# A small vision tower on one core: a bias row loaded with the pixels, mixes ahead of the router, one store on a second queue

## The chip, the cores and the metric

The kernel runs on 1 core of one Trainium2 chip. The metric is the device time of one execution in microseconds: 106.41 us is the median of 3 runs of the kernel before (106.28 to 106.49). The profiled execution took 106.1 us, of which the profile's span covers 103.8 us; 2.3 us lie around it.

## The reference

16 images of 3 x 96 x 96 become 576 tokens of 192 features, then one block of attention by long convolution, then a mixture of experts, everything in float32:

```python
h = patches @ tok_W.T + tok_b                       # 16x16 patches, 36 tokens an image
x = layernorm(h)
proj = x @ w_in + b_in                              # 768 columns: x_proj, z, v1, v2
conv = depthwise_conv(x_proj, filter over positions)
y = conv * v1 * v2 * silu(z) + short_conv(x)        # short_conv: 3 taps
h = h + y @ w_out + b_out
x = layernorm(h)
gates = top 2 of softmax(x @ router_w + router_b)   # 8 experts
h = h + sum_e gates[e] * (gelu(x @ w1[e] + b1[e]) @ w2[e] + b2[e])
```

## The kernel before, in words

Every engine has its own queue of instructions, written out by hand in the order in which they run; semaphores tie the queues together. There is no planner: an instruction that waits holds back all that stands behind it on its engine. Tokens lie in five tiles of 128 (the last has 64).

**Loads.** SyncE (SP) issues the pixels `x_s` tile by tile, the projection weights `win_s` ahead of the last pixel tile, then constants (`pk65`, `pk108`), then six pieces of w1 and six of w2. ScalarE's queue issues the embedding weights. GpSimd (POOL) issues two small loads, the second being the projection's bias row `binx` (L426). That row goes into partition 72 of `xp_s`, which is a view into the memory of `win_s` (L173): so POOL waits until the weights there have been split (`win_lo`) before it issues.

**Attention half.** Products in float32 are made from high and low parts (`xth`, `xtl`, `win_h`, `win_l`), five matrix products for each (`five`, L938). TensorE (PE) runs `project(p)` for four pairs of image groups; ScalarE copies each from the PSUM bank to `xp_s` (L537); `forward(p)` (L1014) transforms 73 rows, 72 tokens and the bias row, and VectorE (DVE) multiplies by the filter's spectrum (L694). `forward(0)` waits for the first copy (`px_ev`), the bias row (`ld_binx`), `pk108` and the spectrum. `inverse` (L1043) transforms back, `mix(h, k)` (L728) multiplies by the gates, `add_short(h, k)` (L735) adds the three-tap convolution, which POOL and ScalarE have prepared, and `merge(t)` (L1061, L1062) applies the output weights. `merge(2)` to `merge(4)` wait for the last `add_short` of the second half of the images.

**Router.** `logits(0)` on PE (L1072 to L1075) is the last thing ahead of the experts. On DVE `logits(0)` (L759 to L776) takes it out of PSUM, finds the two best of eight and leaves the differences `dl`; POOL raises e to them (`exponentials`, L401), and `gate_values` on DVE makes the gates.

**Experts.** 36 steps, 18 hidden blocks for each of two groups of tiles, (0, 1) and (2, 3, 4). PE does `up(i)` (L947), ScalarE `gelu(i)` (L589) and, two steps on, `high(i)` (L603); DVE does `low(i)` (L824), and PE five steps on the second product `down(u)` (L1145 to L1154) for pairs of steps; DVE's `take` (L836) adds it, weighted, to `h2_s`. Between these steps tiles 2 to 4 go through their merge (step 4), norm and transposition: on PE `transpose(1, t)` (L990), on ScalarE `cut_tile` (L475), on DVE `cut(1, t)` (L666), at steps 11 to 13. The transposition of tile 4 uses the PSUM bank of tile 2 and waits for `cut(1, 2)`. POOL makes low parts of w1 (L363, L365) and of w2 (L372) in between.

**Stores.** SP issues five stores (L342), each when `take` of the last unit has finished its tile. In the second group the tiles end in the order 4, 2, 3.

Of the kernel before, what the change touches and what calls it, by code (L numbers as in the profile page):

```python
# [36 lines left out]
D = 192  # L37
# [6 lines left out]
KP = PIX // 128  # L44
PAIRS = IMAGES // 2
# [63 lines left out]
def build(nc, xt, tokw, win, binx, rows128, rows65, rows108, late128, b2, w1, w2, c_sel, out):  # L109
# [3 lines left out]
    with ctx:  # L113
# [56 lines left out]
        spec_s = sb("spec_s", [PF, 2, D])  # L170


        xp_s = win_s[:PTOK + 1, :, :].rearrange("p a n -> p (a n)").rearrange("p (g d) -> p g d", d=D)  # L173
        p_s = [x_s[:PF, n * PAIRS * D:(n + 1) * PAIRS * D].rearrange("p (g d) -> p g d", d=D) for n in range(2)]
        zs_a = sb("zs_a", [DA, 2, HALF])
        zs_b = sb("zs_b", [128, 2, HALF])
# [75 lines left out]
        def taken_by(u):  # L252

            return sum(len(CHUNKS[v // UNITS]) for v in range(u + 1))

        def tile_order(c):

            return CHUNKS[c][-1:] + CHUNKS[c][:-1] if c else CHUNKS[c]

        def unit_bank(u, t):  # L260

            if stacks(t):
                return bank[4 + u % 2], 0
            if u == 2 * UNITS - 1 and t == CHUNKS[-1][1]:
                return bank[3], 0
            return bank[u % 2], (t - CHUNKS[u // UNITS][0]) * D
# [46 lines left out]
        @block.sync  # L313
        def _(sp):
            def load_x(t):
                s, n = TT[t]
                c = slice(KP * s, KP * (s + n))
                sp.dma_start(x_s[:, c], xt[:, c]).then_inc(ld_x[t], 16)

            for k in range(len(FIRST) - 1):  # L320
                c = slice(FIRST[k] * 128, FIRST[k + 1] * 128)
                sp.dma_start(x_s[:, c], xt[:, c]).then_inc(ld_x0[k], 16)
            load_x(1)
            load_x(2)
            load_x(3)
            sp.dma_start(win_s[:, :, :], win).then_inc(ld_win, 16)
            load_x(4)
            sp.dma_start(pk65[:, :], rows65).then_inc(ld_65, 16)
            sp.dma_start(pk108[:, :], rows108).then_inc(ld_108, 16)
            for q in range(2):  # L330
                sp.dma_start(stage[:, q, :], w1[:, q, :]).then_inc(ld_w1[q], 16)
            sp.dma_start(pkl[:, :], late128).then_inc(ld_late, 16)
            sp.dma_start(b2_s[:, :], b2).then_inc(ld_b2, 16)
            for q in range(2, PIECES):
                sp.dma_start(stage[:, q, :], w1[:, q, :]).then_inc(ld_w1[q], 16)
            for q in range(PIECES):
                sp.dma_start(stage2[:, q, :], w2[:, q, :]).then_inc(ld_w2[q], 16)
            for c in range(len(CHUNKS)):
                for k, t in enumerate(tile_order(c)):
                    s, n = TT[t]  # L340
                    sp.wait_ge(taken, taken_by((c + 1) * UNITS - 2) + k + 1)
                    sp.dma_start(out[s:s + n, :], h2_s[:n, t, :]).then_inc(stored, 16)  # L342
            sp.wait_ge(stored, 16 * NT)

        @block.gpsimd
        def _(pool):
# [75 lines left out]
            g.tensor_copy(w1_h[:, :, :W1P], piece1(0)).then_inc(w1_first, 1)  # L422
            pool.wait_ge(powers_set, 1)
            inverse_deviation(0, 3)
            pool.wait_ge(win_lo, 2)
            pool.dma_start(xp_s[PTOK:PTOK + 1, :, :], binx.partition_broadcast(PAIRS).rearrange("(o g) d -> o g d", o=1)).then_inc(ld_binx, 16)  # L426
            inverse_deviation(0, 4)
            pool.wait_ge(xn_ready[0], 2 * NT)
            low_w1(0)
# [17 lines left out]
        def _(act):  # L447
# [76 lines left out]
            def normalise(t):  # L524

                rows = TT[t][1]
                act.wait_ge(nb_ready, t + 1)
                nc.scalar.activation(xn[:rows, t, :DA], h2_s[:rows, t, :DA], ACT.Identity, bias=nb[:rows, t:t + 1],
                                     scale=rs[1][:rows, t:t + 1]).then_inc(xn_ready[1], 1)
                nc.scalar.activation(xn[:rows, t, DA:].rearrange("p (a d) -> p a d", a=2),  # L530
                                     h2_s[:rows, t:t + 1, DA:].broadcast_to([rows, 2, DB]), ACT.Identity,
                                     bias=nb[:rows, t:t + 1], scale=rs[1][:rows, t:t + 1]).then_inc(xn_ready[1], 1)
# [72 lines left out]
            for i in range(NS + HIGH_LAG):  # L605
                if i < NS:
                    gelu(i)
                if i >= HIGH_LAG:
                    high(i - HIGH_LAG)
                if i in W2_STEPS:  # L610
                    high_w2(W2_STEPS[i])
                if i - TR2_LAG in LN2_STEPS:
                    t = LN2_STEPS[i - TR2_LAG]
                    cut_tile(1, t, tr2_done, TR2_BANK[t])
                if i - NORM_LAG in LN2_STEPS:
                    normalise(LN2_STEPS[i - NORM_LAG])

        @block.vector
        def _(dve):
# [48 lines left out]
            def low_w2(q):  # L668
                dve.wait_ge(w2_hi, q + 1)
                c = slice(q * W2P, (q + 1) * W2P)  # L670
                v.tensor_tensor(w2_hl[:, c, 1, :], piece2(q), w2_hl[:, c, 0, :].bitcast(f32), ALU.subtract).then_inc(w2_lo[q], 1)
# [72 lines left out]
            def logits(c):  # L744

                ts = CHUNKS[c]
                n, w = len(ts), slice(ts[0], ts[-1] + 1)
                dve.wait_ge(lg_set, 1)
                dve.wait_ge(rt_done, c + 1)
                dve.wait_ge(ld_128, 16)  # L750
                groups = ((128, ts),) if c == 0 else ((128, ts[:-1]), (TT[-1][1], ts[-1:]))
                for part in range(2):
                    for k, (rows, tiles) in enumerate(groups):
                        g, m = slice(tiles[0], tiles[-1] + 1), len(tiles)
                        src = bank[5][:rows, :2 * E * NT].rearrange("p (t a e) -> p t a e", a=2, e=E)[:, g, part]
                        other = lg[:rows, g, :] if part else rb_s[:rows, None, :].broadcast_to([rows, m, E])
                        if part:
                            dve.wait_ge(lg_ev[c], k + 1)
                        v.tensor_tensor(lg[:rows, g, :], src, other, ALU.add).then_inc(lg_ev[c], 1)  # L759
                dve.wait_ge(lg_ev[c], 2 * len(groups))  # L760
                for t in ts:
                    v.max(mx[:, t, :], lg[:, t, :]).then_inc(mx_ready, 1)
                dve.wait_ge(mx_ready, ts[-1] + 1)
                v.tensor_tensor(dl[:, w, :], lg[:, w, :], mx[:, w, 0:1].broadcast_to([128, n, E]), ALU.subtract).then_inc(dl_ready, 1)  # L764

                for t in ts:
                    last = v.max_index(ix[:, t, :], mx[:, t, :], lg[:, t, :])
                last.then_inc(ix_ready, 1)
                dve.wait_ge(ix_ready, 2 * c + 1)
                v.tensor_copy(ixf[:, w, :], ix[:, w, 0:2]).then_inc(ix_ready, 1)  # L770
                dve.wait_ge(ix_ready, 2 * c + 2)
                iota = iota_s[:, None, :].broadcast_to([128, n, E])
                v.tensor_tensor(m1[:, w, :], iota, ixf[:, w, 0:1].broadcast_to([128, n, E]), ALU.is_equal).then_inc(best, 1)
                v.tensor_tensor(m2[:, w, :], iota, ixf[:, w, 1:2].broadcast_to([128, n, E]), ALU.is_equal).then_inc(best, 1)
                dve.wait_ge(best, 4 * c + 2)
                v.tensor_tensor(mk[:, w, :], m1[:, w, :], m2[:, w, :], ALU.add).then_inc(best, 1)  # L776
# [123 lines left out]
            cut(1, 1)  # L900
            second_gate_a(1)
            second_gate_b(1)
            logits(0)
            mix(1, 1)
            mix(1, 0)
            add_short(1, 1)
            add_short(1, 0)

            for i in range(NS + TAKE_LAG):
                if i < NS and rest_of(i) is not None:  # L910
                    weigh(i)
                if i in LOW_STEPS:
                    low_w2(LOW_STEPS[i])
                if 1 <= i <= NS:
                    low(i - 1)
                if i - TR2_LAG in LN2_STEPS:
                    cut(1, LN2_STEPS[i - TR2_LAG])
                if i == MERGE_STEP - 1:
                    residual(2)
                    residual(3)  # L920
                    residual(4)
                    gate_values(0)
                if i in LN2_STEPS:
                    stats(1, (LN2_STEPS[i],), h2_s)
                if i + 1 in GATE_STEPS:
                    gates_down(GATE_STEPS[i + 1])
                if i == ROUTE_STEP - 1:
                    logits(1)
                if i == ROUTE_STEP + 4:
                    gate_values(1)  # L930
                if i >= TAKE_LAG and (i - TAKE_LAG) % 2 == 1:
                    take((i - TAKE_LAG) // 2)
# [392 lines left out]
```

## Time and profile before

| | us |
|---|---|
| median of 3 runs | 106.41 |
| profiled execution | 106.1 |
| its span | 103.8 |
| PE busy in the span (matmuls) | 97.5 (94%) |
| PEld busy (weight loads) | 89.8 (86%) |
| DVE busy | 79.1 (76%) |
| ACT busy | 60.6 (58%) |
| POOL busy | 37.2 (36%) |
| DMA rate in the load phase (slices of 2.6 us) | 338 to 407 GB/s |

How to read it: busy shares are averages over the whole span. Matmuls overlap in the pipeline and their ends are modelled, so that a gap on PE shows as a gap between the starts of weight loads (PEld) too, and best there. In a timeline row the first number is the start in us from the span's start, the second the time covered, then engine, line, operation, tile written and tiles read, and in brackets the idle time before it with what ended it. The granted TensorE clock is full (1.00) throughout.

### The profile page before, as it was taken

How to read it: one execution, taken by the hardware profiler on the slowest of the kernel's cores; microseconds unless marked ns; L12 is line 12 of the kernel's file. 1: busy time of each engine (PE TensorE's matmuls, PEld its weight loads, DVE VectorE, ACT ScalarE, POOL GpSimd, SP SyncE). 2: the span in 40 equal slices, each digit the busy share in tenths (PEclk: the TensorE clock that was granted, in tenths of full speed). 3: DMA queues.
4: the chain of work that ended last, by engine and by line, in shares of the span. 5: the costliest groups of instructions: out<-in, count | busy, mean ns of one | idle time of the engine just before them, and what ended most of it. 6: DMA issues, size and time to landing. Idle time of an engine off the chain costs nothing. (4 is left out here: it accounts for less than half of the span.)

```text
span 103.8 us, 2182 instructions
## 1 busy us (share of the span) xinstructions
PE 97.5 (94%) x742; PEld 89.8 (86%) x742; DVE 79.1 (76%) x252; ACT 60.6 (58%) x142; POOL 37.2 (36%) x50
## 2 busy tenths in 40 slices
PE   5999999979999999989999899999999999999970
PEld 2499977868988998868999799999999999999960
DVE  3018899739699957999997696795987878978990
ACT  1301696795888879935789935545546543665100
POOL 7100045478179789999363000491000000000000
PEclk9999999999999999999999999999999999999999
DMA  2999999980000000000000000000020000000003
GB/s 26 399 401 407 338 379 399 394 311 12 0 3 9 0 0 0 0 0 0 6 0 0 0 0 6 3 0 0 0 76 6 0 0 0 3 0 6 0 0 95
DMA packets 4304, 8.52 MB, mean 82 GB/s; under 512 B 529, under 2 KB 1990, under 8 KB 4294
## 3 DMA queue, kind: packets, MB, share of 16 engines
q1 hardware_dynamic: 3798, 7.58, 20.3%
q10 hardware_dynamic: 432, 0.79, 2.0%
q8 instruction: 6, 0.10, 0.4%
q0 software_dynamic: 64, 0.02, 0.1%
q14 instruction: 4, 0.03, 0.1%
HBM read 7.94 MB, written 0.44 MB: 81 GB/s over the span
## 5 line engine op out<-in xcount | busy, mean ns | idle before, releaser
L589 ACT ACTIVATE x_s<-bank,pk 128x256 f32<-128x256 f32 (+1 forms) x36 | 17.9, 498 | 21.1 <-PE bank L947 21.0
L947 PE MATMUL bank<-xth,w_h 128*128 128x256 f32 (+1 forms) x72 | 22.0, 311 | 0.1
L824 DVE TENSOR_TENSOR gmhl<-x_s,gmhl 128x256 fp32r<-128x256 f32 (+1 forms) x54 | 17.3, 353 | 6.1 <-ACT gmhl L603 5.9
L1146 PE MATMUL bank<-w_hl,gmhl 128*128 128x192 f32 (+1 forms) x74 | 20.3, 274 | 0.0
L1147 PE MATMUL bank<-w_hl,gmhl 128*128 128x192 f32 (+1 forms) x74 | 20.2, 274 | 0.0
L1145 PE MATMUL bank<-w_hl,gmhl 128*128 128x192 f32 (+1 forms) x74 | 20.2, 273 | 0.0
L947 PE MATMUL bank<-xtl,w_h 128*128 128x256 f32 (+1 forms) x72 | 20.1, 294 | 0.0
L836 DVE SCALAR_TENSOR_TENSOR h_s<-bank,gt,h_s 128x192 f32<-128x192 f32 (+1 forms) x47 | 17.3, 408 | 0.4
L603 ACT ACTIVATE gmhl<-x_s 128x256 fp32r<-128x256 f32 (+1 forms) x36 | 15.5, 437 | 0.0
L947 PEld LDWEIGHTS bank<-xth,w_h 128*128 128x128 f32 x72 | 13.6, 189 | 0.9 <-ACT x_s L589 0.5
L1145 PEld LDWEIGHTS bank<-w_hl,gmhl 128*128 128x128 f32 (+1 forms) x74 | 14.1, 190 | 0.2 <-issue 0.2
L1147 PEld LDWEIGHTS bank<-w_hl,gmhl 128*128 128x128 f32 (+1 forms) x74 | 14.1, 190 | 0.0
L1146 PEld LDWEIGHTS bank<-w_hl,gmhl 128*128 128x128 f32 (+1 forms) x74 | 14.1, 190 | 0.0
L947 PEld LDWEIGHTS bank<-xtl,w_h 128*128 128x128 f32 x72 | 13.5, 188 | 0.0
L401 POOL TENSOR_TENSOR ex<-euler,dl 128x16 f32<-128x16 f32 (+1 forms) x2 | 7.1, 3562 | 10.9 <-DVE dl L764 10.9
L971 PE MATMUL bank<-tokw_s,x_s 128*128 128x192 f32 (+1 forms) x60 | 11.0, 341 | 0.0
L971 PEld LDWEIGHTS bank<-tokw_s,x_s 128*128 128x128 f32 (+1 forms) x60 | 9.9, 190 | 1.1 <-DMA x_s<-xt 0.6
L947 PE MATMUL bank<-xth,w_l 128*128 128x256 f32 (+1 forms) x36 | 10.6, 295 | 0.0
L947 PE MATMUL bank<-xth,win_h 128*128 128x288 f32 (+1 forms) x20 | 7.0, 353 | 0.0
L947 PEld LDWEIGHTS bank<-xth,w_l 128*128 128x128 f32 x36 | 6.8, 190 | 0.0
L389 POOL TENSOR_TENSOR rs<-mv,minus_half 128x1 f32<-128x1 f32 (+1 forms) x7 | 4.8, 686 | 4.8 <-DVE mv L636 4.7
L1043 PE MATMUL bank<-pk,x_s 108*128 108x72 f32 (+1 forms) x64 | 6.3, 250 | 0.0
(139 smaller groups left out, 205.7 us busy)
## 6 DMA issues: line engine op xcount, KB each, us to landing
stage<-w SPq DMA_DIRECT2D x6, 384.0 KB, 9.7
stage<-w SPq DMA_DIRECT2D x6, 288.0 KB, 12.3
x_s<-xt SPq DMA_DIRECT2D x3, 384.0 KB, 6.1
win_s<-win SPq DMA_DIRECT2D x1, 768.0 KB, 8.0
x_s<-xt SPq DMA_DIRECT2D x3, 192.0 KB, 4.3
tokw_s<-tokw ACTq DMA_DIRECT2D x1, 384.0 KB, 4.7
out<-h_s SPq DMA_DIRECT2D x4, 96.0 KB, 1.7
tokw_s<-tokw ACTq DMA_DIRECT2D x1, 288.0 KB, 3.6
```

What stands on the lines that cost most here:

```text
L389: g.tensor_tensor(rs[n][:rows, t:t + 1], mv[n][:rows, t, 1:2], minus_half[:rows, :], ALU.pow).then_inc(rs_ready[n], 1)
L401: g.tensor_tensor(ex[:, w, :], powers_of, dl[:, w, :], ALU.pow).then_inc(exp_done, 1)
L589: nc.scalar.activation(ge[:, i % GE_RING, :w], bank[6 + i % 2][:, :w], ACT.Gelu, bias=par_s[:, P_B1 + j:P_B1 + j + 1]).then_inc(gelu_done, 1)
L603: nc.scalar.activation(gmhl[:, i % RING, :w], src, ACT.Copy).then_inc(gmh_done, 1)
L824: last = v.tensor_tensor(gmhl[:, i % RING, dst], whole[:, src], gmhl[:, i % RING, src].bitcast(f32), ALU.subtract)
L836: return v.scalar_tensor_tensor(acc, src, gt[:n, t, e:e + 1], acc, ALU.mult, ALU.add)
L947: last = mm(dst, a, b, start=start and k == 0, stop=stop and k == len(terms) - 1)
L971: last = mm(bank[t % 2][:n, :D], x_s[:, KP * s + k * n:KP * s + (k + 1) * n], tokw_s[:, k, :], start=k == 0, stop=k == KP - 1)
L1043: last = mm(bank[k][:d1 - d0, g * PTOK:(g + 1) * PTOK], p_s[part][:, h * PAIRS // 2 + g, d0:d1], inv_s[:, part, :], start=part == 0, stop= ...
L1145: mm(acc, high, w2_hl[:, j, 0, :], start=opens, stop=False)
L1146: mm(acc, high, w2_hl[:, j, 1, :], start=False, stop=False)
L1147: last = mm(acc, low, w2_hl[:, j, 0, :], start=False, stop=ends)
```

## The change

Four edits. (1) `xp_s` gets a buffer of its own, and the bias row, now laid out eight times in a row by the host, is loaded by SP right behind the last pixel tile; POOL's wait and load are gone. (2) On DVE the two `mix` and two `add_short` of the second half stand in front of `logits(0)`. (3) In the expert loop on DVE `cut(1, t)` stands in front of `low(i - 1)`. (4) The store of tile 2, the second of the last three, is issued by ScalarE at the end of its queue.

```diff
-        xp_s = win_s[:PTOK + 1, :, :].rearrange("p a n -> p (a n)").rearrange("p (g d) -> p g d", d=D)
+        xp_s = sb("xp_s", [PTOK + 1, PAIRS, D])
...
+        def by_act(c, k):
+            return c == len(CHUNKS) - 1 and k == 1
...
             load_x(4)
+            sp.dma_start(xp_s[PTOK:PTOK + 1, :, :], binx).then_inc(ld_binx, 16)
             sp.dma_start(pk65[:, :], rows65).then_inc(ld_65, 16)
...
                 for k, t in enumerate(tile_order(c)):
-                    s, n = TT[t]
-                    sp.wait_ge(taken, taken_by((c + 1) * UNITS - 2) + k + 1)
-                    sp.dma_start(out[s:s + n, :], h2_s[:n, t, :]).then_inc(stored, 16)
+                    if not by_act(c, k):
+                        s, n = TT[t]
+                        sp.wait_ge(taken, taken_by((c + 1) * UNITS - 2) + k + 1)
+                        sp.dma_start(out[s:s + n, :], h2_s[:n, t, :]).then_inc(stored, 16)
...
             inverse_deviation(0, 3)
-            pool.wait_ge(win_lo, 2)
-            pool.dma_start(xp_s[PTOK:PTOK + 1, :, :], binx.partition_broadcast(PAIRS).rearrange("(o g) d -> o g d", o=1)).then_inc(ld_binx, 16)
             inverse_deviation(0, 4)
...
+            for c in range(len(CHUNKS)):                 # end of ScalarE's queue
+                for k, t in enumerate(tile_order(c)):
+                    if by_act(c, k):
+                        s, n = TT[t]
+                        act.wait_ge(taken, taken_by((c + 1) * UNITS - 2) + k + 1)
+                        act.dma_start(out[s:s + n, :], h2_s[:n, t, :]).then_inc(stored, 16)
...
             second_gate_b(1)
-            logits(0)
             mix(1, 1)
             mix(1, 0)
             add_short(1, 1)
             add_short(1, 0)
+            logits(0)
...
+                if i - TR2_LAG in LN2_STEPS:
+                    cut(1, LN2_STEPS[i - TR2_LAG])
                 if 1 <= i <= NS:
                     low(i - 1)
-                if i - TR2_LAG in LN2_STEPS:
-                    cut(1, LN2_STEPS[i - TR2_LAG])
...
-win=np.stack([win_a, win_b], 1), binx=b_in[:D],
+win=np.stack([win_a, win_b], 1), binx=np.tile(b_in[:D], (1, PAIRS, 1)),
```

## Rows read from the trace of the kernel before

**Rows 1.** Busy time by stretch: PE, PEld, DVE, ACT, POOL, clock, DMA share, GB/s

```profile
40.00:55.00 15.00, 14.52 (x113) 13.37 (x113) 13.99 (x50) 11.20 (x28) 12.30 (x12) 1.00 0.00 1
```

**Rows 2.** Timeline of PEld, ACT and POOL around forward(0); DMA issue with landing time

```profile
16.48 0.58 POOL L426 DMA_DIRECT2D win_s<-binx  x1
...
20.47 0.14 PEld L991 LDWEIGHTS bank<-pk,xn 64*128 64x128 f32 x1
20.52 0.49 ACT L537 ACTIVATE win_s<-bank 72x384 f32<-72x384 f32 x1 [0.40 <-PE bank L947]
21.50 0.26 PEld L1014 LDWEIGHTS bank<-win_s,pk 73*108 73x108 f32 x2 [0.90 <-ACT win_s L537]
...
win_s<-binx POOLq DMA_DIRECT2D x1, 6.0 KB, 5.0
```

**Rows 3.** SP's first two w1 loads, landing times of tile stage, POOL's first use

```profile
5.08 0.84 SPq L331 DMA_DIRECT2D stage<-w  x2
...
DMA to landing us min/median/max: 8.5/11.1/13.3
...
14.17 0.82 POOL L422 CAST w_h<-stage 128x768 fp32r<-128x768 f32 x1 [11.16 <-DVE xn L652]
```

**Rows 4.** Timeline of DVE and PEld, logits(0) to merge(2)

```profile
40.79 0.17 DVE L759 TENSOR_TENSOR lg<-bank,pk 128x16 f32<-128x16 f32 x1 [0.42 <-issue]
41.48 0.17 DVE L764 TENSOR_TENSOR dl<-lg,mx 128x16 f32<-128x16 f32 x1
41.98 0.71 DVE L770 CAST ixf<-ix 128x4 f32<-128x4 uint32 x1
43.14 0.44 DVE L728 TENSOR_TENSOR y_b<-bank,u_b 64x288 f32<-64x288 f32 x1
44.23 0.44 DVE L735 TENSOR_TENSOR y_a<-y_a,xs_a 128x288 f32<-128x288 f32 x1
44.73 0.30 PEld L1061 LDWEIGHTS bank<-pkl,y_a 128*128 128x128 f32 x2 [0.61 <-DVE y_a L735]
```

**Rows 5.** Timeline of POOL in the same stretch

```profile
40.56 1.01 POOL L363 TENSOR_TENSOR w_l<-stage,w_h 128x384 fp32r<-128x384 f32 x1
41.65 1.00 POOL L365 TENSOR_TENSOR w_h<-stage,w_h 64x384 fp32r<-64x384 f32 x1
42.74 2.94 POOL L401 TENSOR_TENSOR ex<-euler,dl 128x16 f32<-128x16 f32 x1
```

**Rows 6.** Timeline of DVE and POOL at the first add_short

```profile
28.69 0.79 POOL L416 TENSOR_TENSOR xs_a<-xs_a,outer_s 128x280 f32<-128x280 f32 x1 [2.39 <-ACT outer_s L522]
28.98 0.82 DVE L735 TENSOR_TENSOR y_a<-y_a,xs_a 128x288 f32<-128x288 f32 x1
```

**Rows 7.** Timeline of DVE and PEld at low(5) and down(2)

```profile
52.78 0.42 DVE L824 TENSOR_TENSOR gmhl<-x_s,gmhl 128x256 fp32r<-128x256 f32 x1
53.45 0.19 PEld L1145 LDWEIGHTS bank<-w_hl,gmhl 128*128 128x128 f32 x1
```

**Rows 8.** Timeline of ACT, DVE and PEld around cut(1, 2) and transpose(1, 4)

```profile
57.30 0.37 ACT L475 ACTIVATE xth<-bank 128x256 fp32r<-128x256 f32 x1
58.36 0.42 DVE L824 TENSOR_TENSOR gmhl<-x_s,gmhl 128x256 fp32r<-128x256 f32 x1 [0.51 <-ACT gmhl L603]
58.70 0.42 DVE L666 TENSOR_TENSOR xtl<-bank,xth 128x256 fp32r<-128x256 f32 x1
59.24 0.14 PEld L990 LDWEIGHTS bank<-pk,xn 64*128 64x128 f32 x1 [0.51 <-issue]
```

**Rows 9.** Timeline of DVE and SP at the end; landing times of tile out

```profile
100.43 0.73 DVE L836 SCALAR_TENSOR_TENSOR h_s<-bank,gt,h_s 128x192 f32<-128x192 f32 x2
...
101.11 0.57 SPq L342 DMA_DIRECT2D out<-h_s  x1
...
101.72 0.43 SPq L342 DMA_DIRECT2D out<-h_s  x1
...
DMA to landing us min/median/max: 1.6/1.7/1.9
```

More of the change, by code:

```diff
@@ L1306 @@
     arrays = dict(
-        xt=xt, tokw=np.concatenate([a["L0_tok_W"].T.reshape(KP, 128, D).transpose(1, 0, 2), all_rows(a["L0_tok_b"])[:, None]], 1), win=np.stack([win_a, win_b], 1), binx=b_in[:D],
+        xt=xt, tokw=np.concatenate([a["L0_tok_W"].T.reshape(KP, 128, D).transpose(1, 0, 2), all_rows(a["L0_tok_b"])[:, None]], 1), win=np.stack([win_a, win_b], 1), binx=np.tile(b_in[:D], (1, PAIRS, 1)),
         rows128=pack(128, ROWS128, ident=const["ident"], par=par, iota=const["iota"],
```

## The prediction, made before the changed kernel was run

> **What bounds the kernel now.** The page comes first: PE is busy for most of the span, and after the load phase nothing but PE comes near its length. The busy time by stretch then says where PE is not alone: between 40 and 55 us PE has 14.52 us of 15 and DVE 13.99 [rows 1], so there a stall of PE and a stall of DVE can both cost. Third come the timelines of the stretches that the edits touch, read for the idle time ahead of a weight load (PEld). Three such gaps lie on PE's path where the change works: 0.90 us ahead of `forward(0)` [rows 2], 0.61 us ahead of `merge(2)` [rows 4], 0.51 us ahead of `transpose(1, 4)` [rows 8]. The end is a chain of its own: DVE's last two `take`, then the last store, which starts 0.56 us after DVE has finished [rows 9]. All else after the loads is driven by PE or by engines that follow it, so I take a gap closed on PE as a shift of all that follows, and check at each later place who might not shift.
>
> **The bias row.** The profile puts PE's wait at 21.50 down to ScalarE's copy of `project(1)`. That copy ends at 20.52 + 0.49 = 21.01, and `forward(0)` doesn't need it, but the copy before it. A wait on DVE ends about 0.06 us after its releaser (44.23 + 0.44 = 44.67, then 44.73 [rows 4]); 0.49 us after is no such release. The bias row fits: issued at 16.48, landed 5.0 us later, 21.48, and PE starts at 21.50 [rows 2]. I conclude that the row was last. With the row there early, `forward(0)` can follow the transposition at 20.47: of the 0.90 idle I count 0.85, leaving 0.05 for the waits that it still passes. POOL loses its 0.58 us issue, which cost nothing: it then waited for DVE anyway.
>
> The row moves to SP, behind the last pixel tile, so pixels and `win_s` don't feel it; the constants and all pieces of w1 and w2 are issued some 0.45 us later, a little more than half of the 0.84 that two issues take [rows 3]. The first to use one is POOL's cast of the first w1 piece at 14.17, which waited for DVE. That piece was issued at 5.08 and landed no earlier than 8.5 us after, 13.58: a slack of 0.59 (the piece can't be one of the slower ones, or the cast would have started later). The queue is backlogged by megabytes then, so a later issue isn't a later landing; the 6 KB themselves are 0.02 us at the 400 GB/s of the load phase (the page's rate by slices), 0.25 if one of 16 engines carries all. Both stay under the slack: cost 0, at the most 0.45. For the whole edit I keep 0.40 to 0.90 and take 0.85. The lower end is the case that the ScalarE copy was the releaser after all (21.01 + 0.06).
>
> Does the 0.85 live on? Up to 40 us DVE, ScalarE and POOL wait for PE repeatedly; the nearest that doesn't is ScalarE's work on the three taps, and ScalarE idles after it, before the next copy. I leave the times below as those of before; the whole stretch simply comes 0.85 earlier.
>
> **Mixes ahead of the router.** DVE stood idle 0.42 us for PE's logits, from 40.37 [rows 4]. The four mixes took 43.14 to 44.67, that is 1.53; `merge(2)` came right after. Now they start at 40.4, and `merge(2)` finds them done long before PE gets there: PE gains 0.61 less 0.05, 0.56. What is late next is DVE. It is busy for nearly all of this stretch [rows 1], and PE's `down(2)` follows DVE's `low(5)` closely: 52.78 + 0.42 = 53.20, PE at 53.45 [rows 7], so with the 0.05 of a release only 0.20 of PE's 0.56 is free; the rest must come from DVE's own gain g, and the term is the smaller of 0.56 and 0.20 + g.
>
> For g the new neighbours count. An `add_short` reads two SBUF tensors, and beside a POOL instruction it took 0.82 instead of 0.44, ending 0.32 us after POOL's end (29.80 against 29.48) [rows 4, 6]: held, not slowed. In the new place the first `add_short` is due at 40.41 + 0.72 = 41.13 (two of the four at their pitch of 0.36), in the middle of POOL's L363, which ends at 41.57 [rows 5]: it ends at 41.89, the second right behind at 42.25, and POOL's L365 goes after it, to 43.25. The router's `dl` comes 0.69 after its first instruction (41.48 less 40.79), so at 42.94, held to 43.25, done at 43.42. From there to the end of the router took 41.65 to 43.14, 1.49; of it the cast L770 took 0.71, ending 42.69 with POOL's L365 (42.65) [rows 4, 5], against 0.17 for the small instructions around it (L759, L764), so 0.95 now that only the exponentials run beside it. DVE is through at 44.37 instead of 44.67: g = 0.30, and PE gains min(0.56, 0.50) = 0.50. The exponentials start at 43.5 instead of 42.74, and end with DVE still ahead of its `gate_values`.
>
> Bounds: without any holding of the adds g is 0.92, and the term 0.56. If POOL slips in between the two adds, the second ends 43.2, the router at 45.0, g = -0.34, and the term is -0.14.
>
> The page "SBUF — State Buffer" of the Trainium skill, section "SBUF: two separate sides", says that this port pair is an exclusive lock which the first comer keeps for its whole instruction, against a VectorE instruction with two SBUF inputs. On L416 the trace agrees with it (0.32 us after POOL's end). On the power instruction it does not: L735 at 44.23 took its plain 0.44 inside L401's 42.74 to 45.68 [rows 4, 5]. By the rule this edit's term would be -2.1 (rival D), by the rows 0.50.
>
> **Cut ahead of low.** `transpose(1, 4)` started at 59.24, 0.12 after `cut(1, 2)` ended (58.70 + 0.42), 0.51 idle on PEld [rows 8]. The cut's input was there at 57.30 + 0.37 = 57.67, while DVE stood idle 0.51 before `low(10)` at 58.36: the cut, 0.42, now fits into that idle time and ends near 58.3, ahead of the transposition's 58.73. PE gains 0.46; `low(10)` isn't later, since ScalarE sets it. Bounds 0 (the cut is due later than I think) and 0.51.
>
> **A store on ScalarE.** DVE ends at 100.43 + 0.73 = 101.16; SP issued the store of tile 2 from 101.11 to 101.68 and that of tile 3, the last, at 101.72 [rows 9]. Without the middle one SP starts the last at 101.16 + 0.05: 0.51 earlier. ScalarE's own begins at about 100.9, when tile 2 is done, and lands 1.6 to 1.9 us on, by 102.8, ahead of the last (101.21 + 1.6). Nothing is queued behind ScalarE's wait. Bounds 0 and 0.56; taken 0.51.
>
> **Sum.** 0.85 + 0.50 + 0.46 + 0.51 = 2.32. Against the profiled execution, 106.1, that is 103.8; that execution lies 0.31 under the median, so for a median of 106.41 it is 104.1.
>
> **Rivals.** B: POOL's L365 gets in between the two adds. For it: POOL is due at 41.65, before the second add; against it: when the first add ends, the second stands ready on the engine that has the port. 0.85 - 0.14 + 0.46 + 0.51 = 1.68: 104.7.
>
> C: Two gaps were hidden anyway: ScalarE's copy did release `forward(0)` (0.40), and the last store lands no earlier, as two stores share the DMA engines (0). For it: the profile names the copy. Against it: the bias row's 21.48 fits to 0.02. 0.40 + 0.50 + 0.46 = 1.36: 105.0.
>
> D, slower: POOL's exponentials hold DVE's two-tensor instructions until they end. They now start at 43.5, with 2.94 to go, so what stands behind `dl` would wait until 46.44, DVE would leave the router at about 46.95, g = -2.3, and `down(2)` would come 2.1 late: 0.85 - 2.1 + 0.46 + 0.51 = -0.28, 106.7. It decides against the change as soon as DVE comes out of the router more than 2.0 us later than before (1.82 us from the other edits and the 0.20 of slack). For it: L416 does hold DVE; against it: 0.44 beside L401. It's the skill's rule of above, taken at its word.
>
> E: Gaps close but DVE or ScalarE give the time back before 60 us, so nothing is left: 106.4.
>
> **Chances.** Forecast 0.57 (its own range 103.7 to 104.5), B 0.18, C 0.15, D 0.05, E 0.05. What can be told from no change is 0.2%, 0.2 us. Faster 0.90, same 0.05, slower 0.05. Range: the low end is all upper bounds against the profiled execution (0.90 + 0.56 + 0.51 + 0.56 = 2.53, 103.6); the high end takes in B and C with a bit to spare: 105.2.
>
> **What would show it.** Right: no idle ahead of `forward(0)`, of `merge(2)` and of `transpose(1, 4)` on PEld; the last store's issue within 0.1 us of DVE's last `take`; `add_short` stretched to about 0.8 once; PE waiting up to 0.1 us at `down(2)`. Wrong: `forward(0)` still waiting for ScalarE (C); a wait of PE at `gates_across(0)` or `down(1)`, `down(2)` of half a microsecond and more (B, D); w1's first piece landing after 14.2.

## The result, and the profile after

| | before | after |
|---|---|---|
| median of the runs, us | 106.34 (106.28 to 106.49) | 105.23 (104.83 to 105.41) |
| ratio to before, 95% interval | 1 | 0.9901 (0.9873 to 0.9928) |
| profiled execution: time, span, us | 106.1, 103.8 | 104.83, 102.8 |

The change makes the kernel 1.1 us faster, 1.0% (0.7 to 1.3). The forecast was 104.1, a gain of 2.3; the result lies just above the range, which ended at 105.2. Two of the four terms came out near what was worked out, one came out just below nothing and one at a quarter of its size.

The first lines of the profile page after, with busy time, share of the span and instructions of each engine. PE still spans nearly everything:

```profile
span 102.8 us, 2182 instructions
PE 98.1 (95%) x742; PEld 89.4 (87%) x742; DVE 79.5 (77%) x252; ACT 60.5 (59%) x142; POOL 36.5 (36%) x49
```

Where the time came from is read by setting the same weight load of both traces side by side: the difference of its start times says how far PE is ahead at that place. It changes only where a gap closes or opens. The timeline of PEld after (start, duration, engine, line, tiles; in brackets the idle time ahead and what ended it):

```profile
20.65 0.14 PEld L1001 LDWEIGHTS bank<-pk,xn 64*128 64x128 f32 x1
20.86 0.27 PEld L1024 LDWEIGHTS bank<-xp_s,pk 73*108 73x108 f32 x2
...
43.31 0.19 PEld L957 LDWEIGHTS bank<-xtl,w_h 128*128 128x128 f32 x1
43.42 0.30 PEld L1071 LDWEIGHTS bank<-pkl,y_a 128*128 128x128 f32 x2
...
49.76 0.13 PEld L1098 LDWEIGHTS bank<-pk,ghl 128*48 128x48 f32 x2 [0.28 <-DVE ghl L808]
50.11 0.19 PEld L1155 LDWEIGHTS bank<-w_hl,gmhl 128*128 128x128 f32 x1 [0.23 <-ACT gmhl L607]
...
52.80 0.19 PEld L1155 LDWEIGHTS bank<-w_hl,gmhl 128*128 128x128 f32 x1
...
55.15 0.19 PEld L957 LDWEIGHTS bank<-xth,w_h 128*128 128x128 f32 x1 [0.18 <-ACT x_s L593]
...
58.31 0.14 PEld L1000 LDWEIGHTS bank<-pk,xn 64*128 64x128 f32 x1
```

Two of their counterparts in the timeline before do not stand among the rows above, `down(1)` and `up(12)`:

```profile
50.93 0.19 PEld L1145 LDWEIGHTS bank<-w_hl,gmhl 128*128 128x128 f32 x1
...
55.70 0.19 PEld L947 LDWEIGHTS bank<-xth,w_h 128*128 128x128 f32 x1
```

So PE's lead is 0.64 us at `forward(0)` (21.50 to 20.86 [rows 2]), 1.31 at `merge(2)` (44.73 to 43.42 [rows 4]), 0.82 at `down(1)` (50.93 to 50.11), 0.65 at `down(2)` (53.45 to 52.80 [rows 7]), 0.55 at `up(12)` (55.70 to 55.15) and 0.93 at `transpose(1, 4)` (59.24 to 58.31 [rows 8]), and stays at 0.92 to the last products. It gained three times as forecast, 0.64 and 0.67 and 0.38, and between 49 and 56 us it gave 0.76 back. The whole span to hundredths of a us, before and then after (its length, the busy time of PE, PEld, DVE, ACT and POOL, clock, DMA share, GB/s):

```profile
0.00:103.84 103.84, 97.48 (x742) 89.78 (x742) 79.05 (x252) 60.64 (x142) 37.18 (x50) 1.00 0.23 82
...
0.00:102.78 102.78, 98.07 (x742) 89.40 (x742) 79.47 (x252) 60.52 (x142) 36.49 (x49) 1.00 0.23 83
```

It is shorter by 1.06: 0.92, and some 0.13 that the end added.

Why DVE could not follow shows in its timeline after, over the mixes and the router:

```profile
40.58 0.68 DVE L745 TENSOR_TENSOR y_b<-y_b,xs_b 64x288 f32<-64x288 f32 x1
41.19 1.26 DVE L745 TENSOR_TENSOR y_a<-y_a,xs_a 128x288 f32<-128x288 f32 x1
...
43.05 0.18 DVE L774 TENSOR_TENSOR dl<-lg,mx 128x16 f32<-128x16 f32 x1
...
43.54 0.17 DVE L780 CAST ixf<-ix 128x4 f32<-128x4 uint32 x1
43.75 0.17 DVE L783 TENSOR_TENSOR m<-pk,ixf 128x16 f32<-128x16 f32 x1
...
44.13 0.75 DVE L681 TENSOR_TENSOR w_hl<-stage,w_hl 128x576 fp32r<-128x576 f32 x1
```

and in POOL's timeline of the same stretch after:

```profile
39.93 1.02 POOL L369 TENSOR_TENSOR w_l<-stage,w_h 128x384 fp32r<-128x384 f32 x1
41.03 1.11 POOL L371 TENSOR_TENSOR w_h<-stage,w_h 64x384 fp32r<-64x384 f32 x1
43.37 2.92 POOL L407 TENSOR_TENSOR ex<-euler,dl 128x16 f32<-128x16 f32 x1 [1.23 <-DVE dl L774]
```

L369 and L371 are the L363 and L365 of before [rows 5]. The first add ended at 40.58 + 0.68 = 41.26, 0.31 after L369 (40.95); the second at 41.19 + 1.26 = 42.45, again 0.31 after L371 (42.14). POOL's L371 got in between two adds that stand back to back on DVE, and the second add, 0.44 by itself [rows 4], cost 1.26.

### The profile page after: what moved, and what is told of

Its sections match the earlier page's. It is cut to its first block and busy times, and to the rows that moved or that the text cites. A ratio compares the mean times of both kernels' runs of the same rounds, so it can differ in the third digit from the quotient of the medians.

```text
span 102.8 us, 2182 instructions
## 1 busy us (share of the span) xinstructions
PE 98.1 (95%) x742; PEld 89.4 (87%) x742; DVE 79.5 (77%) x252; ACT 60.5 (59%) x142; POOL 36.5 (36%) x49
## 5 line engine op out<-in xcount | busy, mean ns | idle before, releaser
L407 POOL TENSOR_TENSOR ex<-euler,dl 128x16 f32<-128x16 f32 (+1 forms) x2 | 7.1, 3550 | 11.7 <-DVE dl L774 11.7
```

Source lines behind the costliest of these rows:

```text
L407: g.tensor_tensor(ex[:, w, :], powers_of, dl[:, w, :], ALU.pow).then_inc(exp_done, 1)
```

## The experiments

Theory: the two edits of PE's inputs (row, cut) give what they were worked out at; the mixes' edit gives its gain back because POOL's L371 comes between the adds; the last store issues earlier but lands later. Rivals: the mixes' loss lies in the exponentials, which hold DVE (D); DVE is simply too full, and no change of POOL's order helps; the row or the cut gave little, and the mixes much.

**The bias row, undone.** The row goes back into `win_s`, on POOL's queue after `win_lo`.

```diff
-        xp_s = sb("xp_s", [PTOK + 1, PAIRS, D])
+        xp_s = win_s[:PTOK + 1, :, :].rearrange(...)
...
-            sp.dma_start(xp_s[PTOK:PTOK + 1, :, :], binx).then_inc(ld_binx, 16)
...
+            pool.wait_ge(win_lo, 2)
+            pool.dma_start(xp_s[PTOK:PTOK + 1, :, :], binx.partition_broadcast(PAIRS)...).then_inc(ld_binx, 16)
...
-binx=np.tile(b_in[:D], (1, PAIRS, 1)),
+binx=b_in[:D],
```

> The changed kernel with its first edit alone undone: the bias row again in the memory of win_s, loaded by POOL. Theory (the row was what forward(0) waited for): a gap of 0.6 to 0.9 us ahead of forward(0) on PEld is back, forward(0) starts when the row lands, about 5 us after POOL's issue, and the time rises by 0.5 to 0.8 us over the changed kernel, to 105.7 to 105.9. Rival (ScalarE's second copy released it): the gap is 0.4 us, the rise 0.3.

Measured: 105.76 us, 0.9960 of before (0.9936 to 0.9984), against the change's 0.9901: the row is worth some 0.6 us. Its timeline and its list of DMA issues (the last number is us from issue to landing) show the old gap again, closed by the row's landing at 16.54 + 4.9 = 21.44, though the profile once more names ScalarE:

```profile
16.54 0.58 POOL L431 DMA_DIRECT2D win_s<-binx  x1
...
21.50 0.27 PEld L1025 LDWEIGHTS bank<-win_s,pk 73*108 73x108 f32 x2 [0.84 <-ACT win_s L542]
...
win_s<-binx POOLq DMA_DIRECT2D x1, 6.0 KB, 4.9
```

**The mixes, undone.**

```diff
+            logits(0)
             mix(1, 1)
             ...
             add_short(1, 0)
-            logits(0)
```

> The changed kernel with its second edit alone undone: logits(0) again in front of the mixes on DVE. Theory (POOL's L371 got the shared port between the two add_short, so DVE left the router late and PE lost at gates_across, down(1), down(2) and up(12) what it had gained at merge(2)): this edit was worth -0.1 to 0.1 us, so the time stays within 0.15 us of the changed kernel's 105.2, with the 0.61 us gap ahead of merge(2) back and the waits at gates_across and down(1) gone. Rival (the edit brought its predicted 0.50 and the shortfall lies elsewhere): 0.5 us slower, 105.7.

Measured: 105.15 us, 0.9905 (0.9882 to 0.9929), the same as with the edit. The gap ahead of `merge(2)` is back, and the waits at `gates_across(0)`, `down(1)` and `up(12)` are gone: the edit moved 0.6 us of idle time from one place to four others, `down(2)` being the fourth.

```profile
43.77 0.30 PEld L1071 LDWEIGHTS bank<-pkl,y_a 128*128 128x128 f32 x2 [0.60 <-DVE y_a L745]
```

**POOL's part of the collision moved away.** POOL's `low_w1(5)`, the L369 and L371 that stand against the adds, goes behind its last deviation; nothing on DVE changes.

```diff
-            low_w1(5)
             exponentials(0)
             ...
             inverse_deviation(1, 4)
+            low_w1(5)
```

> The changed kernel with POOL's low_w1(5) moved from in front of exponentials(0) to behind inverse_deviation(1, 4). Nothing of POOL then runs beside the second add_short. Theory: the second add_short takes 0.44 instead of 1.26, DVE leaves the router 0.7 us earlier, the waits of PE at gates_across and down(1), down(2) go or halve, and the time falls by 0.5 to 0.75 us to 104.5 to 104.7. Rival (DVE is late because the router itself now comes last, whatever POOL does): within 0.15 us of the changed kernel.

Measured: 104.44 us, 0.9832 (0.9800 to 0.9864), 0.7 us below the change. DVE's timeline: both adds take their plain 0.44, and the instruction after the router starts at 43.35 instead of 44.13, in a trace where the adds came 0.27 us later (40.85 against 40.58):

```profile
40.85 0.44 DVE L745 TENSOR_TENSOR y_b<-y_b,xs_b 64x288 f32<-64x288 f32 x1
41.22 0.44 DVE L745 TENSOR_TENSOR y_a<-y_a,xs_a 128x288 f32<-128x288 f32 x1
...
43.35 0.75 DVE L681 TENSOR_TENSOR w_hl<-stage,w_hl 128x576 fp32r<-128x576 f32 x1
```

POOL's exponentials ran beside the same instructions as in the change:

```profile
42.58 2.92 POOL L407 TENSOR_TENSOR ex<-euler,dl 128x16 f32<-128x16 f32 x1 [2.45 <-DVE dl L774]
```

PE waits at none of these places any more: its lead over the kernel before is 1.03 at `merge(2)` (43.70) and still 1.02 at `up(12)` (54.68). That settles it against both rivals: the loss goes with `low_w1(5)` and not with the exponentials, and DVE was not too full.

**More of POOL's work moved.** As the last, with `low_w2(3)` behind the deviation as well.

```diff
-            low_w1(5)
             exponentials(0)
             ...
-            low_w2(3)
             ...
             inverse_deviation(1, 4)
+            low_w2(3)
+            low_w1(5)
```

> As the kernel with low_w1(5) late, and low_w2(3) late as well, behind inverse_deviation(1, 4): gate_values on DVE meets one POOL piece instead of two. Theory of the port: the product L800, 1.21 us while a POOL piece runs, takes some 0.2, DVE has the gates 1 us earlier; PE had no waits left there, so at most 0.2 us more than the kernel with low_w1(5) late, and the pieces moved hold DVE's low once or twice at 54 to 58 us: 104.3 to 104.7. Rival (PE still follows DVE there): 0.5 us or more faster than that kernel.

Measured: 104.15 us, 0.9824 (0.9775 to 0.9873). Beyond the 0.9832 of the one move nothing is told apart. DVE's product L800 takes 0.17 us in this profile, against 1.21 beside POOL's L378 in the change, but with the one move PE had no wait left that this could shorten.

**The cut, undone.** Tried twice, the second time beside a new run of the change on one chip.

```diff
-                if i - TR2_LAG in LN2_STEPS:
-                    cut(1, LN2_STEPS[i - TR2_LAG])
                 if 1 <= i <= NS:
                     low(i - 1)
+                if i - TR2_LAG in LN2_STEPS:
+                    cut(1, LN2_STEPS[i - TR2_LAG])
```

> The changed kernel with its third edit alone undone: cut(1, t) behind low(i - 1) again. Theory (transpose(1, 4) waits for cut(1, 2), and in the changed kernel it doesn't): transpose(1, 4) comes 0.38 us later against the weight loads ahead of it, and the time rises by 0.3 to 0.45 us. Rival (the gain is given back before the end): within 0.15 us of the changed kernel.

Measured: 105.22 us, 0.9897 (0.9867 to 0.9928): by its time not told from the change, 0.9901, which ran elsewhere. That missed what was expected, while the trace had the gap of 0.52 back. Hence the pair, first the change itself:

> The changed kernel once more, beside the three that follow, so that all four share a chip. Every theory: about 1.1 us faster than before, ratio near 0.990. Its trace shows whether the later first weight load (4.76 us instead of 4.45) belongs to the change or to the run: if to the run, it lies anywhere between 4.4 and 4.8.

Measured: 104.77 us, 0.9870 (0.9841 to 0.9899), 0.3% below the first run of the same kernel, whose interval begins at 0.9873.

> The changed kernel with the third edit undone, timed beside the changed kernel itself. Theory (trace: transpose(1, 4) is 0.39 us later against its upstream, and nothing gives it back): 0.3 to 0.45 us slower than the changed kernel of the same call. Rival (given back after 60 us or hidden): within 0.15 us.

Measured: 105.45 us, 0.9917 (0.9893 to 0.9940), 0.68 above the change beside it, more than expected; 0.38 lies inside what two such intervals allow. Of the two profiled executions this one was 0.38 behind at `forward(0)` already (21.09 against 20.71), where the edit can't act, and 0.73 behind at `transpose(1, 4)` (58.89 against 58.16). By time alone the two tries disagree, so the 0.38 of the cut rests on the traces. The timeline has the gap of before [rows 8]:

```profile
58.89 0.13 PEld L1000 LDWEIGHTS bank<-pk,xn 64*128 64x128 f32 x1 [0.52 <-issue]
```

**The store, undone.**

```diff
         def by_act(c, k):
-            return c == len(CHUNKS) - 1 and k == 1
+            return False
```

> The changed kernel with its fourth edit alone undone: SP issues all five stores. Theory (the last store is issued 0.5 us earlier but lands 0.4 us later, 2.1 instead of 1.7 us after its issue, because it shares the DMA engines with ScalarE's store): 0.05 to 0.2 us slower than the changed kernel, the landing time of the last store back at 1.7. Rival (the edit brought its 0.5, and something ahead of the tail lost as much): 0.5 us slower.

Measured: 105.0 us, 0.9900 (0.9876 to 0.9924): by its time the edit is worth nothing that can be told. In the profile it takes 2.70 us from DVE's end (100.37) to the span's end (103.07), as before, against 2.55 in the change. The stores land in 1.6 to 1.9 us again:

```profile
DMA to landing us min/median/max: 1.6/1.7/1.9
```

**The store left out.** Tile 2's store is not issued at all, so its rows of the output are not written; the store ahead of the last is then that of tile 4, of 48 KB.

```diff
-            sp.wait_ge(stored, 16 * NT)
+            sp.wait_ge(stored, 16 * (NT - 1))
...
-                        act.dma_start(out[s:s + n, :], h2_s[:n, t, :]).then_inc(stored, 16)
```

> The changed kernel without the store of tile 2, the one on ScalarE's queue (its rows of the output aren't written). Theory (two stores in flight slow the last one): the last store is issued at the same place, 0.05 us after DVE's last take, lands after 1.7 instead of 2.1 us, and the time falls by 0.4 us to 104.8. Rival (the landing grew for a reason that has nothing to do with the second store): landing 2.1, time unchanged within 0.15.

Measured: 104.6 us, 0.9855 (0.9829 to 0.9882), 0.5 us below the change. SP's timeline and the landing times of tile `out`: the last store starts as early after DVE's end (100.41) as in the change, and lands as fast as before.

```profile
100.44 0.50 SPq L348 DMA_DIRECT2D out<-h_s  x1
...
DMA to landing us min/median/max: 1.6/1.8/1.9
```

From DVE's end to the end of the span it takes 102.62 - 100.41 = 2.21 us, against 2.55 in the change and 2.68 before. So nearly all of the forecast's 0.51 is there when the store is gone, and a quarter when it stands beside the last.

**Another store on ScalarE.** Tile 4's instead of tile 2's, once in the change and twice with POOL's work moved.

```diff
         def by_act(c, k):
-            return c == len(CHUNKS) - 1 and k == 1
+            return c == len(CHUNKS) - 1 and k == 0
```

With `low_w1(5)` late:

> As the kernel with low_w1(5) late, but ScalarE issues the store of tile 4, the first and smallest of the last three, and SP those of tiles 2 and 3. Theory of the shared DMA engines: SP starts the store of tile 2 about 0.2 us earlier than in the kernel before and that of tile 3 right after, 0.2 to 0.25 us later than ScalarE's sharing allowed, and it lands after 1.8 instead of 2.1: the end moves by less than 0.15 us either way. Rival (two queues cost by themselves): landing stays at 2.1 and the time rises by 0.2.

Measured: 103.95 us, 0.9773 (0.9745 to 0.9801), the fastest of all; with `low_w2(3)` late too:

> The changed kernel with low_w1(5) and low_w2(3) of POOL behind inverse_deviation(1, 4) and the store of tile 4 instead of tile 2 on ScalarE: the version that the runs so far point to. Theory: 1.1 us for the change, 0.7 for the second add_short, up to 0.2 for the gates, nothing from the store: 2.0 us faster than before, 104.1 to 104.3. Rival (the moved POOL pieces hold DVE elsewhere): no faster than the kernel with low_w1(5) alone late, 104.4 to 104.6.

Measured: 104.2 us, 0.9841 (0.9799 to 0.9883). And in the change alone:

> The changed kernel with the store of tile 4 instead of tile 2 on ScalarE and nothing else. Theory (three stores in flight share the DMA engines, whichever queue issues which): the time from DVE's last take to the end of the span stays between 2.45 and 2.65 us (2.57 in the changed kernel), the time within 0.15 us of the changed kernel of the same call. Rival (which store shares matters, as the 103.95 of the kernel with both edits suggests): 0.4 us faster.

Measured: 105.06 us, 0.9878 (0.9856 to 0.9901), 0.29 above the change beside it (104.77), twice the 0.15 that was expected, and not 0.4 faster as the rival had it; its profile was 0.73 behind at `forward(0)` already (21.44 against 20.71). From DVE's end to the span's end it takes 2.54 us there, and the landing stays at 2.1: it does not matter which of the stores ScalarE issues. So the 0.6% between 103.95 and the 104.44 of `low_w1(5)` alone, on another chip, doesn't come from that store by any row; it stays open.

## Why the prediction was wrong

**The row: right.** Worked out 0.85. PE's lead at `forward(0)` is 0.64, in a trace where the transposition ahead of it came 0.18 later than before (20.47 [rows 2] to 20.65): 0.82. In all twelve profiles with the row on SP's queue `forward(0)` starts 0.20 or 0.21 after that transposition, where it was 1.03 before. The transposition itself starts anywhere between 20.33 and 21.24 in them; the differences arise almost wholly before 8 us, at the first pixels, which SP issues ahead of the row. With the row on POOL's queue there are two profiles, 20.47 and 20.51, so whether a part of the 0.18 is a cost of the edit, which the forecast put at nothing, isn't shown; the time of the row undone, some 0.6, leaves room for it. Rereading the 0.90 as the DMA's, against the engine that the profile names, was right. The copy that it names still runs in the timeline after when `forward(0)` starts at 20.86:

```profile
20.70 0.49 ACT L541 ACTIVATE xp_s<-bank 72x384 f32<-72x384 f32 x1 [0.40 <-PE bank L957]
```

So it was no condition of `forward(0)`, and the first half of rival C is refuted. With the row back on POOL's queue the gap is back and closes 0.06 after the row's landing. The slack of w1's first piece held: POOL's first cast starts at 14.36, and waits for DVE, as before [rows 3].

**The mixes: wrong, and this is the step that failed.** PE's gain at the place itself came as worked out, 0.67 against 0.56. The gain of DVE, g, that was to let PE keep it did not: "it ends at 41.89, the second right behind at 42.25, and POOL's L365 goes after it". The second ended at 42.45 in a frame already 0.63 earlier, so 0.83 late, with POOL's instruction ahead of it. DVE leaves the router at 44.13 instead of 44.60, 0.47 earlier where 0.63 is what PE was ahead: g = -0.16 instead of 0.30. PE's lead falls from 0.63 ahead of the edit to 0.55 behind it, a term of -0.08 instead of 0.50, close to the -0.14 of rival B. The argument against B, that the second add "stands ready on the engine that has the port", was from no row. The records after show the opposite order: POOL's L371 starts at 41.03, 0.08 after its forerunner, while the second add is recorded from 41.19; whether this order decided it isn't shown. All eight profiles that keep both orders have 0.68 to 0.70 and 1.25 or 1.26 for the two adds: it isn't chance.

The way back is the chain that the prediction named, with one more link. PE waits 0.28 at `gates_across(0)` for DVE's `ghl` and 0.23 at `down(1)`, where the profile names ScalarE, but DVE's `low(4)` ended 0.06 before (49.63 + 0.42 = 50.05); at `down(2)` DVE's `low(5)` sets it:

```profile
49.63 0.42 DVE L834 TENSOR_TENSOR gmhl<-x_s,gmhl 128x256 fp32r<-128x256 f32 x1
...
52.31 0.41 DVE L834 TENSOR_TENSOR gmhl<-x_s,gmhl 128x256 fp32r<-128x256 f32 x1
```

52.31 + 0.41 = 52.72, and `down(2)` starts 0.08 later; the 0.20 that was free there is used up. The link not foreseen is `up(12)`: ScalarE works back to back from its normalisation to the `gelu` that `up(12)` waits for, the normalisation waits for POOL, and POOL for DVE's statistics `mv`. So this loss is DVE's too. POOL's and ScalarE's timelines after:

```profile
50.80 0.65 POOL L395 TENSOR_TENSOR rs<-mv,minus_half 128x1 f32<-128x1 f32 x1 [1.56 <-DVE mv L646]
...
51.85 0.49 ACT L532 ACTIVATE xn<-h_s,nb,rs 128x128 f32<-128x128 f32 x1 [0.93 <-POOL nb L398]
```

POOL's instruction had started at 51.26 before: it is 0.46 earlier, as much as DVE's exit from the router.

**D: refuted.** The change's exponentials ran from 43.37 to 46.29, and L780, L783 and L681 took 0.17, 0.17 and 0.75 inside them. The Trainium skill's page "SBUF — State Buffer", section "SBUF: two separate sides", has the lock kept for the whole instruction: the trace agrees for L369 and L371, where the adds end 0.31 us after POOL's end, and not for the 2.92 us of L407.

**The cut: right in its mechanism, a little small.** Worked out 0.46; the lead grows from 0.55 to 0.93, so 0.38. DVE cuts in its idle time, done 0.67 us ahead of the transposition at 58.31:

```profile
57.22 0.42 DVE L676 TENSOR_TENSOR xtl<-bank,xth 128x256 fp32r<-128x256 f32 x1
```

**The store: half right, and mis-sized; this step failed too.** The issue came as worked out. DVE, ScalarE and SP at the end, with the landing times of tile `out`, after:

```profile
99.83 0.40 DVE L846 SCALAR_TENSOR_TENSOR h_s<-bank,gt,h_s 128x192 f32<-128x192 f32 x1
99.94 0.35 ACTq L626 DMA_DIRECT2D out<-h_s  x1
100.26 0.51 SPq L348 DMA_DIRECT2D out<-h_s  x1
...
DMA to landing us min/median/max: 1.7/2.1/2.1
```

SP starts the last store 0.03 after DVE's end (100.23); before it was 0.56 [rows 9]. But the sum let the landing stand at what it was before, and it grew: the last three stores, now issued 0.32 or 0.33 us apart instead of 0.57 and 0.62, all land 2.1 us after issue. From DVE's end to the span's end 2.68 (103.84 - 101.16) became 2.55 (102.78 - 100.23): the term is 0.13 instead of 0.51. That is near the second half of rival C. Whether it is the DMA engines that the stores share, as C has it, or the second queue by itself, is not separated: no run issues them so close together on one queue. The page "Trainium Kernel Development and Optimization", section "Key Constraints", of the Trainium skill says that several queues feed the same 16 DMA engines and that issuing from several saves issue time only; the trace agrees, with 0.53 saved in issue and 0.4 more in landing.

**The sum.** 0.82 - 0.08 + 0.38 + 0.13 = 1.25, less the 0.18 of the late start: 1.07, against the two spans' difference of 1.06. The last fault is in the chances. B and the second half of C don't exclude each other, one being about POOL's order and the other about DMA engines, yet the text priced each alone. Both together, from its own terms, give 0.85 - 0.14 + 0.46 + 0 = 1.17, hence 105.2 for the median of before: the result, and the very end of the range. That it meets the result so closely is partly luck: against these four terms the measured ones are off by -0.03, 0.06, -0.08 and 0.13, and the late start takes 0.18.

## What to carry to other kernels

A gap closed on the engine that bounds the kernel is worth only what the next engine can follow: ask first where the moved instructions collide in their new place, and if another engine's work there has no due time, move that work too (here one line of POOL's order was worth 0.7 us, more than the edit). An issue moved to a free queue is worth the issue time only as long as its transfer doesn't run beside the one that ends the kernel; price issue and landing as two terms. Rivals that are about different places can come true together: add them before setting the end of a range.

## What the runs showed of the hardware

- Back-to-back DVE instructions don't always keep POOL out. POOL's L371 came between two adds and the second took 1.26 us instead of 0.44, in all eight profiles with that order. In the kernel before, on the other hand, POOL's first L372 took 2.65 us (from 45.66) beside DVE's back-to-back two-tensor instructions from 45.61 to 47.02, and 1.59 in the change. What decides who goes first was not settled.
- A POOL instruction of 2.92 us on 128x16 elements (L407) held none of DVE's two-tensor instructions beside it, while 1.0 us ones on 384 columns did.
- A 48 KB and two 96 KB stores issued 0.32 us apart, one of them on a second queue, land in 2.1 us each; with some 0.6 us between them on one queue, in 1.7 to 1.9.
- The profile put PE's wait at `forward(0)` down to a copy on ScalarE that had ended 0.49 us earlier. The load that had landed 0.02 us before PE's start fits as the releaser, and in the change `forward(0)` starts while that copy still runs.
- In the profiled execution of the kernel with `low_w1(5)` late and tile 4's store on ScalarE, the granted clock was 1.00 (2.4 GHz) from 39 to 40 us, 0.50 (1.2 GHz) from 41 to 43 and 1.00 again from 44 on. PE had been busy 2.00 of 2.00 us from 36 to 38, 0.82 of the next and 1.00 of the one after. This execution took 105.05 us, 1.1 above the median of 103.95. The line is its busy time from 41 to 42 us (PE, PEld, DVE, ACT, POOL; clock; DMA share; GB/s):

```profile
41.00:42.00 1.00, 1.00 (x7) 1.00 (x6) 0.90 (x6) 0.47 (x1) 0.00 (x0) 0.50 0.00 0
```
